# Retuned side stages and warming products in a fused attention and expert kernel

### What does this kernel compute?

```python
x = x + global_latent_attn(rmsnorm(x, norm1_w), ...)   # causal, 16 heads of 8, 4 key groups
x = x + local_gqa_attn(rmsnorm(x, norm2_w), ...)       # the same heads, window of 32
x = layernorm(hidden + x)
shared = silu(xt @ sg_w.T) * (xt @ su_w.T) @ sd_w.T
probs = sigmoid(xt @ router_w.T + routing_bias)        # 8 experts, the best 2 of each token
y = (silu(g) * u) @ wd for the chosen experts, weighted with their share
out = layernorm(x + shared + routed)
```

### What does the change do?

The rest, as in the diff:

```diff
-ROUTE_AT = {0: 143, 1: 163, 2: 186, 3: 4, 4: 8, 5: 1}
+ROUTE_AT = {0: 143, 1: 162, 2: 186, 3: 4, 4: 8, 5: 4}
-LOCAL_OFFSETS = {3: [2], 4: [2], 5: [1, 9], 6: [1, 6], 7: [2, 7]}
+LOCAL_OFFSETS = {3: [3], 4: [1], 5: [1, 9], 6: [2, 7], 7: [2, 7]}
-PAUSES = {(1, 3, 4): 40, (0, 0, 1): 2, (0, 0, 4): 2}
+PAUSES = {(1, 3, 4): 41, (0, 0, 1): 2, (0, 0, 4): 2}
-START_DELAYS = {(1, 3, 4): 3, (0, 2, 4): 2, (1, 0, 0): -1, (1, 0, 4): 8, (1, 1, 4): -3, (0, 2, 0): -2, (1, 2, 4): -2}
+START_DELAYS = {(1, 3, 4): 3, (0, 2, 4): 2, (1, 0, 0): -1, (1, 0, 4): 11, (0, 2, 0): -2, (1, 3, 0): -3}
-CLEAR_VALUES_AT = {-38: 1, -37: 2}
-CLEAR_KEYS_AT = {-22: 1, -28: 0}
-CLEAR_BLOCKS_AT = {-31: 0, -23: 1}
+CLEAR_VALUES_AT = {-37: 2, -36: 1}
+CLEAR_KEYS_AT = {-24: 0, -22: 1}
+CLEAR_BLOCKS_AT = {-31: 0, -26: 1}
-BLOCK_ONES_AT = {-12: 0, 5: 1}
-BAND_AT = -8
-REPEAT_BAND_AT = -5
-ROUTE_CONSTANTS_AT = 3
+BLOCK_ONES_AT = {-12: 0, 4: 1}
+BAND_AT = -10
+REPEAT_BAND_AT = -7
+ROUTE_CONSTANTS_AT = -1
-WARM = {('wo', 2): (3, 0), ('turn_parts', 3, 2): (3, 0), ('weigh', 9): (3, None), ('weigh', 37): (7, 0), ('score', 97): (2, 0), ('turn_parts', 10, 2): (3, 0), ('score', 138): (2, 0), ('score', 168): (2, 0), ('score', 177): (2, 0), ('route_turn', 0): (5, 0), ('score', 188): (2, 0), ('turn_tokens', 14): (3, 0), ('project', 14, 0): (8, 1), ('score', 248): (2, 0), ('choose_rank', 3): (8, 0), ('weigh', 136): (3, 1), ('score', 265): (15, 0), ('weigh', 149): (3, 0), ('weigh', 150): (9, 0), ('wo', 50): (3, 0), ('score', 308): (4, 0), ('wo', 57): (4, 0), ('weigh', 170): (4, 0), ('wo', 59): (7, 0), ('turn_tokens', 17): (10, 0), ('fill_gate', 4): (12, 0), ('turn_parts', 17, 2): (3, 0), ('score', 316): (7, 1), ('wo', 63): (7, 0), ('turn_parts', 2, 2): (9, 0)}
+WARM = {('turn_parts', 3, 2): (7, 0), ('weigh', 37): (6, 1), ('score', 138): (2, 0), ('score', 168): (4, 0), ('score', 177): (3, 0), ('score', 192): (3, 0), ('turn_tokens', 14): (3, 0), ('wo', 35): (3, 0), ('score', 248): (4, 0), ('choose_rank', 3): (9, 0), ('score', 265): (15, 0), ('score', 277): (3, 0), ('wo', 50): (3, 0), ('score', 308): (4, 0), ('wo', 57): (4, 0), ('weigh', 170): (4, 0), ('wo', 59): (7, 0), ('turn_tokens', 17): (10, 0), ('fill_gate', 4): (6, 0), ('turn_parts', 17, 2): (3, 0), ('score', 316): (3, 0), ('score', 4): (3, 0), ('turn_parts', 2, 2): (16, 0), ('weigh', 135): (1, 1), ('weigh', 150): (6, 0)}
-LATE_BEGIN = 1
+LATE_BEGIN = 0
-LATE_TOKENS = {4: (0, 2), 5: (2, 5), 6: (5, 8)}
-LATE_TURNS = (7, 9)
+LATE_TOKENS = {5: (0, 2), 6: (2, 5), 7: (5, 8)}
+LATE_TURNS = (8, 9)
-FINAL_SENDS = 10
-PICK_AT = {1: {'blocks': 4, 'ends': 5, 'starts': 6, 'past': 7, 'rows': 8, 'experts': 8}, 2: {'prob': 12, 'first': 12, 'second': 13, 'third': 13, 'weights': 13, 'totals': 14, 'scan': 14, 'slots': 14, 'slot1': 15, 'slot2': 15, 'blocks': 16, 'ends': 16, 'starts': 18, 'past': 19, 'rows': 19, 'experts': 19}}
+FINAL_SENDS = 9
+PICK_AT = {1: {'blocks': 5, 'ends': 7, 'starts': 7, 'past': 7, 'rows': 8, 'experts': 8}, 2: {'prob': 10, 'first': 10, 'second': 11, 'third': 11, 'weights': 11, 'totals': 12, 'scan': 12, 'slots': 12, 'slot1': 13, 'slot2': 13, 'blocks': 14, 'ends': 14, 'starts': 16, 'past': 19, 'rows': 20, 'experts': 20}}
```

### Where does the old version spend its time?

How to read it: one execution, slowest core, us unless ns; L and a number is a source line. 1 busy time by engine, 2 the same in 40 slices (tenths; PEclk the granted TensorE clock), 3 DMA queues, 4 the chain that set the end, 5 groups by cost and what they waited for, 6 DMA issues and landing times. The chain is left out here.

```text
span 699.7 us, 12475 instructions
## 1 busy us (share of the span) xinstructions
PE 613.1 (88%) x4017; PEld 326.7 (47%) x4017; DVE 492.5 (70%) x1332; ACT 431.7 (62%) x597; POOL 374.7 (54%) x430
## 2 busy tenths in 40 slices
PE   2589989899999999999899999999979999899950
PEld 1233233344444345444244434457666776576850
DVE  3656786767986598977679797387757577245773
ACT  4586988777777877667875648444714544343433
POOL 3466655636433645433423777723774557777822
PEclk9999999999999999999999999999999999999995
DMA  9346307800000010000000011100022331436162
GB/s 260 146 156 218 125 2 220 280 4 2 2 5 1 1 18 6 12 5 16 16 1 6 17 43 33 47 8 3 7 83 69 83 83 52 116 94 196 42 191 60
DMA packets 56558, 47.76 MB, mean 68 GB/s; under 512 B 27392, under 2 KB 53664, under 8 KB 55840
## 3 DMA queue, kind: packets, MB, share of 16 engines
q1 hardware_dynamic: 45408, 35.63, 17.5%
q0 software_dynamic: 4352, 9.05, 3.8%
q10 hardware_dynamic: 6736, 2.30, 1.2%
HBM read 35.29 MB, written 28.98 MB: 92 GB/s over the span
## 5 line engine op out<-in xcount | busy, mean ns | idle before, releaser
L945 ACT ACTIVATE prob<-ps_s 128x1024 f32<-128x1024 f32 x320 | 308.7, 1025 | 103.6 <-PE ps_s L1303 67.3
L1345 PE MATMUL ps_v<-prob,va 128*32 128x512 f32 x1152 | 153.1, 612 | 3.6 <-POOL prob L833 2.9
L1303 PE MATMUL ps_s<-qs,ks 32*128 32x512 f16 x576 | 103.5, 390 | 23.3 <-ACT prob L945 15.7
L1588 POOL DMA_INDIRECT y_rows<-y,to_row x72 | 70.0, 972 | 39.4 <-DVE y L1709 21.8
L1303 PEld LDWEIGHTS ps_s<-qs,ks 32*128 32x128 f16 x576 | 25.4, 91 | 134.9 <-ACT prob L945 85.0
L833 POOL TENSOR_SCALAR_AFFINE_SELECT prob<-prob 128x1024 f32<-128x1024 f32 x64 | 69.7, 1108 | 23.6 <-ACT prob L945 23.1
L1094 DVE STREAM_TRANSPOSE sums<-ps_v 128x512 f32<-128x512 f32 x62 | 44.2, 713 | 52.7 <-PE ps_v L1339 30.8
L1621 ACT ACTIVATE gated<-ps_gu 128x512 f32<-128x512 f32 x46 | 27.5, 597 | 76.9 <-PE ps_gu L1816 63.3
L1816 PE MATMUL ps_gu<-weights,rows_t 128*128 x144 | 68.0, 594 | 0.0
L1339 PE MATMUL ps_v<-prob,vd 128*128 128x256 f32 (+1 forms) x292 | 58.9, 349 | 2.1 <-DVE marked L1115 1.5
L1339 PEld LDWEIGHTS ps_v<-prob,vd 128*128 128x128 f32 x292 | 49.3, 191 | 13.5 <-issue 4.6
(11 more groups left out here) (231 smaller groups left out, 1051.1 us busy)
## 6 DMA issues: line engine op xcount, KB each, us to landing
x_rows<-in_blank SPq DMA_DIRECT2D x8, 2112.0 KB, 9.8
rows<-x_rows SPq DMA_DIRECT2D x72, 66.0 KB
chosen_y<-y_rows SPq DMA_DIRECT2D x8, 512.0 KB, 6.0
weights<-in_weights SPq DMA_DIRECT2D x1, 3456.0 KB, 13.6
vd<-v_rows SPq DMA_DIRECT2D x128, 4.0 KB
out<-result ACTq DMA_DIRECT2D x8, 256.0 KB, 2.2
marked<-in_hidden SPq DMA_DIRECT2D x3, 512.0 KB, 5.5
r_in<-in_hidden SPq DMA_DIRECT2D x6, 256.0 KB, 2.9
```

What stands on the lines that cost most here:

```text
L945: act.activation(probs_at(n, 0, SLOT_COLS), scores_at(n, 0, SLOT_COLS), ACT.Exp, scale=HD ** -0.5 / GAIN ** 2).then_inc(exped, 1)
L1303: last = pe.matmul(scores_at(n, j * BANK, BANK).rearrange("p (r q) -> p r q", r=REP), ks[b % QUERY_BATCHES][rows, kt * P:(kt + 1) * P], qs ...
L1345: last = pe.matmul(bank[g * VW:(g + 1) * VW, :, :], va[b % VALUE_BATCHES][:, kt, g, :], probs_at(n + g // 2, g % 2 * BANK, BANK).rearrange ...
L1588: pool.indirect_dma_start(y_rows, bass.IndirectOffsetOnAxis(ap=to_row[:, m, t:t + 1], axis=0), y[m][:, t, :], None).then_inc(y_sent[half_o ...
```

### How long did it take before?

| | |
|---|---|
| median of 3 runs | 706.99 us (706.08 to 707.47) |
| the profiled execution | 701.55 us, its span 699.7 us |
| TensorE products | 613.1 us busy, 88% of the span |
| TensorE weight loads | 326.7 us, 47% |
| VectorE | 492.5 us, 70% |
| ScalarE | 431.7 us, 62% |
| GpSimd | 374.7 us, 54% |
| products with zeros | 152 into side banks, 39.2 us with overlap; 3 into another |

### What did the forecast say?

Bounds: TensorE's instruction stream in attention, the last chunk's side chain at its tail, GpSimd's transfers in the expert stage. Terms +1.2 - 0.5 + 0 - 2.4 - 1.4 = -3.1 us, from 706.99 to 703.9; range 699.8 to 708.5.

### Did it help?

Run time went down by 1.2%.

| | before | after |
|---|---|---|
| first comparison, median | 707.23 us (706.08 to 709.11, 4 executions) | 697.43 us (695.54 to 700.32, 4) |
| ratio | | 0.988 [0.985, 0.991] |
| all executions of this study, mean | 704.8 us (699.8 to 709.3, 121) | 698.3 us (695.5 to 702.7, 17) |
| the profiled execution | 701.55 us, clock 0.981 | 695.54 us, clock 0.973 |

A forecast was written before the change was run, and what follows sets the result against it.

The forecast's parts named there:

- The middle: Attention between start and tail: moved tiles and stages 0 (bounds -2 and +2), fewer zeros -0.5 us (ends 0 and -3.5).
- The chain's tail: End of attention to the hand-over to the experts: path 2.9 us shorter, -2.4 after +0.5 for clock.
- Rotation: Last chunk's second rotation goes ahead of `weights` on VectorE, so GpSimd's add and what follows come 1.4 us earlier.
- Zeros before the last projection: Seven products of zeros before the last output projection go, so it starts about 1.5 us sooner.
- Clock at the hand-over: TensorE nearly idle for 4 us there; if its clock falls, the expert stage's start slows: +0.5 us, bounds 0 and +1.7.
- Experts: Expert stage: earlier late sum -0.5, earlier last choice and dispatch -0.9 through GpSimd's stream; -1.4 us, bounds 0 and -3.
- Start: First 40 us: more products of zeros before early turns, less an allowance for moved clearing: +1.2 us, bounds 0 and +2.5.
- The middle gives too: Rival: moved turns and local tiles end waits and one slow-clock place goes, 3.7 us on top: 700.2; chance 0.19.
- Lost clock: Rival: fewer zeros in 150 to 520 us leave holes where the clock falls; 710.7 with four new places; chance 0.18.

The follow-up runs named there:

- tokens_pair: Before with local chunks' move_tokens at 9.0 instead of 9.5 and the eight products of zeros before chunk 14's projection left out: 703.27 us against 702.49, ratio 1.001.
- only_zeros: Before with the change's table of products of zeros alone (132 in place of 155): 709.57 us, ratio 1.007 to before.
- only_side: Before with all the change's tables except the expert stage's and the products of zeros: 704.71 us, ratio 0.999 to before.

### Why was the prediction wrong?

- **The middle** is the step that failed: 0 for the moved tiles and stages and -0.5 for the zeros. Measured: -2.5 at the same lost clock (-4.7, -2.6 and -2.5 in the change's three traces, -3.0, -4.3 and -2.5 with the lost clock taken out). The order is the larger term: it alone gives 2.3 without any zeros, and the old places of local tiles and starts take it all back. I had weighed the moved tiles against TensorE's waits for exponentials, which fell by 1.5 us only. VectorE's time fell by 3.6 to 4.7 in this stretch, but with the old places 2.3 of that stayed and the gain did not; by which wait the order pays stays open. The zeros that went give between nothing and 1.4 us, where I had 0.5 and a lower end of 3.5. I took them away in thought, but left the waits that they cover where before has them. tokens_pair and only_zeros show that my reading of before was right (there they are free, or cost clock when gone), and wrong for an order in which the waits that they cover have moved.
- **The chain's tail** had nearly the right size, 2.3 of 2.9 us, in part by other terms. Rotation -1.4: measured -1.4, alone. Zeros before the last projection -1.5: measured -0.15 by the first gate product. I had GpSimd's last additions end 0.25 us ahead of VectorE's path; they end 0.94 behind it, and the slow turning products take another 0.46. The other 0.8 us, which I had counted at nothing, came with the side tables (0.5, only_side) and with the fewer zeros among the fillers.
- **Clock at the hand-over** was mis-sized: +0.5 taken, 0 to 1.7 allowed. It costs that 0.46 before the first gate product and 1.2 to 1.8 after it, more than the removed zeros give.
- **Experts** had the right size for a wrong reason: -1.4, and -1.5 alone in the trace, where the clock is kept. I named GpSimd's stream as the bound and gave TensorE's 2.74 us nothing. The bound was TensorE, by 1 us or so; the stream is late next. Whole executions give more (2.7 us by the ratio), which fits a wait of 2.7 us that also loses clock in some executions of before: two of the seven traces with before's dispatch do so (607 and 601 us), and none of the thirteen with the new one.
- **Start** +1.2: the three traces are 2.2, 1.4 and 1.6 us behind at the 41st exponential, and 1.4, 0.2 and 0.3 at the 121st. The ten products are worth about 1 of it. In the first trace GpSimd's band went ahead of a `pair_parts` and cost TensorE a wait of 1.1 us; I had allowed one of up to 1 for a diagonal behind the band, and costed it at nothing. The other two traces don't have that wait.
- **The rivals.** "The middle gives too" is what happened, at 0.19, though not by the waits that it named. "Lost clock" happened beside it in part: 21.1 us of lost clock in the change's executions against 17.6, of which the idle end accounts for about 2.
- **The base.** The three executions that I started from had a median 2.2 us above the mean of 121, so the forecast of 703.9 and its range stood too high by about that. Against the 6.0 and 8.4 us of the two later comparisons, the forecast's 3.1 is half or less.

### What carries over to other kernels?

Products that only keep TensorE's clock belong to one order of work: cost a removed one against the order that the change makes, since beside the old order the same removal can be free or dear. Where a gain on one engine is taken, look for the engine that is full over the next 10 us, as it may take the gain back. And where two engines both run without holes to the end, the bound is the one whose delay moves the end, for which two executions with different clocks, or one edit that moves one of the engines alone, are a ready experiment.

### What did the runs show of the hardware?

- One program in one order loses the clock at different places from one execution to the next, and its time spreads by 1.4% (699.8 to 709.3 us, 121 executions), most of it so (correlation 0.93). Chips differ in it too: 15.7 us of lost clock and a mean of 702.8 us on one, 18.4 and 705.9 on another.
- A slow stretch can cost much less than the clock that it loses: the one at 51 us in the second trace of before cost 0.2 us by the 21st exponential, the one at 607 us 1.3 by the end, each with 1.7 us of lost clock.
- Near 33 us nine products of zeros take 2.92 us and later seven take 1.69, at a clock shown as 1.00 for both the earlier trace rows: the row of the clock does not show the first slow products.
- A 128x8 multiply with both inputs in SBUF took 1.18 and 1.12 us where it started inside a GpSimd instruction, and ended with it both times; before, it took 0.17.
